# Layer norm of the last stage's first batch inside the attention, early raw weights, a third expert buffer, and a combine by tiles

## The edit

Expert weights get a third staging tile, so the first stage loads three pieces and later loads run three ahead; the rope results share one staging tile. The combine adds, normalizes and transposes tile by tile. SyncE, not ScalarE, issues the loads of wqc (in the combine), wvo and kvs (in the attention). The attention also normalizes and transposes batch 0 for the last FFN in the slots of its last batch, and from the 25th pair on loads the first group of the FFN's raw weights, two pieces of it into the xT tiles of batches 1 and 2. The FFN's layer norm starts at batch 1, whose transposes stand at its fourth group of columns instead of the third.

```diff
-    def __init__(self, sc, keep, tag, xn, psT, mv=None, rstd=None):
-        self.k, self.xn, self.psT = keep, xn, psT
+    def __init__(self, sc, keep, tag, xn, psT, mv=None, rstd=None, b0=0):
...
 
     def rows(self, nc, v, b, waits=True):
 
-        self.inverse(nc, v, b, b)
+        self.inverse(nc, v, b, b - self.b0)
         for n in range(NT):
-            if waits and b > 0:
-                v.wait_ge(self.s_xt, 4 * b - 3 + n)
+            if waits and b > self.b0:
+                v.wait_ge(self.s_xt, 4 * (b - self.b0) - 3 + n)
             nc.vector.tensor_scalar(self.xn[n][:, :], self.k.x[:, 4 * b + n, :], self.mv[:, n, 0:1],
                                     self.rstd[:, n:n + 1], ALU.subtract, ALU.mult).then_inc(self.s_xn, 1)
 
...
+        self.s_wqc = sc.sem("wqc_back")
...
-            sp.wait_ge(s_zero, 1)
+            sp.wait_ge(s_id, 1)
...
-                if h in (12, 13):
+                if h in (12, 13, 14):
                     expert_load(sp, e_raw, s_eraw, d["w13_e"], d["w2_e"], h - 12)
...
-    return ([sc.sb(f"e_raw{i}", [P, KD * HE]) for i in range(2)],
-            [sc.sem(f"e_raw_loaded{i}") for i in range(2)])
+    return ([sc.sb(f"e_raw{i}", [P, KD * HE]) for i in range(3)],
+            [sc.sem(f"e_raw_loaded{i}") for i in range(3)])
...
-            for n in range(2, 5):
-                sp.wait_ge(s_wlo, n - 1)
+            for n in range(3, 6):
+                sp.wait_ge(s_wlo, n - 2)
                 expert_load(sp, raw, s_raw, w13, w2, n)
...
-                src, hi = split_src(n % 2, m), split_dst(e, m, 0)
-                if n < 5:
-                    pool.wait_ge(s_raw[n % 2], 16 * (n // 2 + 1))
+                src, hi = split_src(m, m), split_dst(e, m, 0)
+                if e == 1:
+                    pool.wait_ge(s_raw[m], 32)
                 else:
-                    pool.wait_ge(s_next[n % 2], 16 * ((n - 3) // 2))
+                    pool.wait_ge(s_next[m], 16 * (e - 1))
                 nc.gpsimd.tensor_scalar(hi, src, SC, 1.0, ALU.mult, ALU.mult)
                 nc.gpsimd.tensor_scalar(src, src, SC, 1.0, ALU.mult, ALU.mult)
                 pool.drain()
                 nc.gpsimd.tensor_tensor(split_dst(e, m, 1), src, hi, ALU.subtract).then_inc(s_ready, 1)
-                if n + 2 < 3 * E:
+                if n + 3 < 3 * E:
                     pool.wait_ge(s_ready, n + 1)
-                    expert_load(pool, raw, s_next, w13, w2, n + 2)
+                    expert_load(pool, raw, s_next, w13, w2, n + 3)
...
-        raw, s_raw = first or ffn_raw(sc, tag, NJ)
+        early, s_early = first
+        raw, s_raw = ffn_raw(sc, tag, NJ)
...
-            ln = LayerNorm(sc, keep, "ln3", [sc.sb(f"ln3_xn{n}", [P, D]) for n in range(NT)], psD) if norm else None
+            ln = LayerNorm(sc, keep, "ln3", [sc.sb(f"ln3_xn{n}", [P, D]) for n in range(NT)], psD, b0=1) if norm else None
...
-                a.wait_ge(s_raw[m], 16 * g + 16)
-                nc.scalar.activation(split_dst(par, m)[:, 0, :], raw[m][:, :], ACT.Copy, scale=SC).then_inc(s_whi, 1)
+                if isinstance(g, int) and g == 0:
+                    a.wait_ge(s_early[m], 16)
+                else:
+                    a.wait_ge(s_raw[m], 16 * g)
+                src = early[m] if isinstance(g, int) and g == 0 else raw[m][:, :]
+                nc.scalar.activation(split_dst(par, m)[:, 0, :], src, ACT.Copy, scale=SC).then_inc(s_whi, 1)
 
             def split_lo(v, g, par, m):
                 v.wait_ge(s_whi, 3 * g + m + 1)
-                nc.vector.scalar_tensor_tensor(split_dst(par, m)[:, 1, :], raw[m][:, :], SC, split_dst(par, m)[:, 0, :],
+                src = early[m] if isinstance(g, int) and g == 0 else raw[m][:, :]
+                nc.vector.scalar_tensor_tensor(split_dst(par, m)[:, 1, :], src, SC, split_dst(par, m)[:, 0, :],
                                                ALU.mult, ALU.subtract).then_inc(s_wlo, 1)
...
             def _(a):
-                if norm:
-                    ln.root(nc, a, 0, 0)
                 for m in range(3):
                     split_hi(a, 0, 0, m)
-                if norm:
-                    ln.highs(nc, a, 0)
-                    ln.root(nc, a, 1, 1)
+                ln.root(nc, a, 1, 0)
...
-                                if ahead and b == 0 and j == 1:
+                                if ahead and b == 0 and j == 2:
                                     ln.highs(nc, a, 1)
-                                    ln.root(nc, a, 2, 2)
+                                    ln.root(nc, a, 2, 1)
...
             def _(v):
-                if norm:
-                    ln.stats(nc, v, 0)
-                    ln.rows(nc, v, 0)
                 for m in range(3):
                     split_lo(v, 0, 0, m)
-                if norm:
-                    ln.lows(nc, v, 0)
-                    ln.stats(nc, v, 1)
-                    ln.rows(nc, v, 1)
+                ln.stats(nc, v, 1)
+                ln.rows(nc, v, 1)
...
-                    if norm and isinstance(g, int) and g == 0:
-                        pe.wait_ge(ln.s_lo, 4 * b + 4)
+                    if norm and isinstance(g, int) and g == 0 and b > 0:
+                        pe.wait_ge(ln.s_lo, 4 * b)
                     for j in range(NJ):
                         n = u * NJ + j
                         q = (b * NJ + j) % 2
-                        if norm and isinstance(n, int) and n == 2:
+                        if norm and isinstance(n, int) and n == 3:
                             ln.transposes(nc, pe, 1)
                         if not (isinstance(n, int) and n < 2):
                             pe.wait_ge(s_h32, n - 1)
...
-                if norm:
-                    ln.transposes(nc, pe, 0)
                 up(0, 0, 0, 0)
                 pair(0, NG == 2)
...
             wqc_back(sp, keep, scratch, 0, 2, s_w)
+            wqc_back(sp, keep, scratch, 2, H // 2, keep.s_wqc)
             sp.wait_ge(s_w, 64)
...
-            ln.root(nc, a, 0, 0)
-            ln.highs(nc, a, 0)
+            for n in range(NT + 1):
+                if n < NT:
+                    a.wait_ge(s_var, n + 1)
+                    nc.scalar.activation(std[:, n:n + 1], mv[:, n, 1:2], ACT.Sqrt, bias=keep.eps[:, 0:1]).then_inc(s_std, 1)
+                if n > 0:
+                    a.wait_ge(s_xt, n)
+                    nc.scalar.activation(keep.xT[:, 0, :, 0, (n - 1) * P:n * P],
+                                         ps_T[n - 1][:, :].rearrange("p (k t) -> p k t", k=KD), ACT.Copy).then_inc(s_hi, 1)
 
         @block.vector
         def _(v):
+            def lower(n):
+                v.wait_ge(s_hi, n + 1)
+                nc.vector.tensor_tensor(keep.xT[:, 0, :, 1, n * P:(n + 1) * P],
+                                        ps_T[n][:, :].rearrange("p (k t) -> p k t", k=KD),
+                                        keep.xT[:, 0, :, 0, n * P:(n + 1) * P], ALU.subtract)
+
             for n in range(NT):
                 v.wait_ge(s_y[n], 32)
                 xs = keep.x[:, n, :]
                 for c in range(2):
                     nc.vector.scalar_tensor_tensor(xs, y[n][c][:, :], keep.gates[:, c, n:n + 1], xs, ALU.mult, ALU.add)
                     v.drain()
-            ln.stats(nc, v, 0)
-            ln.rows(nc, v, 0)
-            ln.lows(nc, v, 0)
+                nc.vector.bn_stats(st[:, n, :], xs)
+                v.drain()
+                nc.vector.bn_aggr(mv[:, n, :], st[:, n, :]).then_inc(s_var, 1)
+                v.wait_ge(s_std, n + 1)
+                nc.vector.reciprocal(rstd[:, n:n + 1], std[:, n:n + 1])
+                v.drain()
+                nc.vector.tensor_scalar(xn[n][:, :], xs, mv[:, n, 0:1], rstd[:, n:n + 1], ALU.subtract,
+                                        ALU.mult).then_inc(s_xn, 1)
+                if n > 0:
+                    lower(n - 1)
+            lower(NT - 1)
 
         @block.tensor
         def _(pe):
-            ln.transposes(nc, pe, 0)
-
-
-
-
-
-
-def stage_attention(nc, keep, scratch):
+            for n in range(NT):
+                pe.wait_ge(s_xn, n + 1)
+                for k in range(KD):
+                    last = nc.tensor.transpose(ps_T[n][:, k * P:(k + 1) * P], xn[n][:, k * P:(k + 1) * P], keep.ident[:, :])
+                last.then_inc(s_xt, 1)
+
+
+def stage_attention(nc, keep, scratch, early, s_early, w13, w2):
 
...
+        def coming(p, t, slots, last=False):
+
 
             b, k = p // HP, p % HP
-            return (b, slots.index((k, t))) if b < B - 1 and (k, t) in slots else None
+            return (b, slots.index((k, t))) if b < B - 1 + last and (k, t) in slots else None
...
+        @block.sync
+        def _(sp):
+            sp.dma_start(keep.wvo[:, :, :, :].rearrange("p h l n -> p h (l n)"),
+                         scratch.wvo[:, :, :].rearrange("h p n -> p h n")).then_inc(s_wvo, 16)
+            for b in range(1, B):
+                kvs_back(sp, keep, scratch, b, s_kvs)
+            sp.wait_ge(s_qps, (B - 1) * HP)
```

(87 more changed lines are left out.)

23 lines of the change are left out of this document (12 added, 11 removed).

## The program it belongs to

```python
x = x + _L0_xattn_ref(ctx_512, _layernorm(x), ...)   # blend of x with a sparse learned adjacency
x = x + _L0_ffn_ref(_layernorm(x), ...)              # 8 experts, 2 for each token, and a shared FFN
x = x + _L1_xattn_ref(_layernorm(x), ctx_512, ...)   # attention of 16 heads, latent keys with rope
x = x + _L1_ffn_ref(_layernorm(x), ...)              # gated FFN: 512 -> 2048 -> 512

def _L1_ffn_ref(x, w_gate, w_up, w_down):
    gate = jnp.einsum('bsd,hd->bsh', x, w_gate)
    up = jnp.einsum('bsd,hd->bsh', x, w_up)
    return jnp.einsum('bsh,dh->bsd', jax.nn.silu(gate) * up, w_down)
```

## Baseline

| what | before |
|---|---|
| median of 3 runs | 1862.2 us (1860.63 to 1864.72) |
| the profiled execution's own time | 1868.14 us |
| its span | 1866.4 us |
| TensorE matmul (PE) busy | 1685.9 us (90%) |
| VectorE (DVE) busy | 1075.2 us (58%) |
| ScalarE (ACT) busy | 697.6 us (37%) |
| GpSimd (POOL) busy | 477.6 us (26%) |
| mean granted TensorE clock | 0.95 |

### One profiled run, no edit

One profiled execution on the slowest core, in us unless ns is written; L12 is line 12 of the kernel. 1 busy time (PEld: TensorE's weight loads), 2 busy tenths in 40 slices (PEclk: granted clock), 3 DMA queues, 4 the chain that ended last, 5 costly groups with the idle time before them and its releaser, 6 DMA issues. The chain is left out here.

```text
span 1866.4 us, 28904 instructions
## 1 busy us (share of the span) xinstructions
PE 1685.9 (90%) x10260; PEld 837.4 (45%) x10261; DVE 1075.2 (58%) x2338; ACT 697.6 (37%) x1412; POOL 477.6 (26%) x538
## 2 busy tenths in 40 slices
PE   5599999499999547999999999999799999999999
PEld 2344444166566313444444444444344444444444
DVE  6888885122222247778888887777574333334332
ACT  5334433122222226666666666666331111111000
POOL 3010111577777414234223322222000000000000
PEclk7599999799999868999999999999999999999999
DMA  6353550545545450001000000000211000000001
GB/s 197 100 171 108 173 186 29 197 164 184 170 159 179 147 180 24 1 12 32 4 1 24 24 1 1 1 1 1 84 53 36 33 15 32 23 1 1 1 34 57
DMA packets 68426, 132.61 MB, mean 71 GB/s; under 512 B 15184, under 2 KB 25808, under 8 KB 66768
## 3 DMA queue, kind: packets, MB, share of 16 engines
q1 hardware_dynamic: 52976, 80.12, 12.9%
q0 software_dynamic: 11616, 43.52, 7.1%
q10 hardware_dynamic: 3712, 7.34, 1.1%
HBM read 88.75 MB, written 42.21 MB: 70 GB/s over the span
## 5 line engine op out<-in xcount | busy, mean ns | idle before, releaser
L1903 POOL TENSOR_SCALAR p<-p,rinv 128x512 f32<-128x512 f32 x256 | 184.7, 734 | 435.5 <-DVE rinv L2116 435.5
L2046 ACT ACTIVATE p<-psS,nmx 128x512 f32<-128x512 f32 x256 | 173.8, 683 | 137.2 <-DVE nmx L2120 137.1
L2125 DVE TENSOR_TENSOR pT<-psT,pT 128x512 f16<-128x512 f32 x256 | 174.7, 683 | 49.4 <-ACT pT L2039 49.3
L1606 ACT ACTIVATE f_silu<-f_psG 128x512 f32<-128x512 f32 x64 | 38.2, 597 | 398.1 <-PE f_psU L155 398.0
L1655 DVE SCALAR_TENSOR_TENSOR f_silu<-f_psU,f_silu 128x512 f32<-128x512 f32 x64 | 44.3, 691 | 218.2 <-ACT f_silu L1606 218.2
L2039 ACT ACTIVATE pT<-psT 128x512 f16<-128x512 f32 x256 | 138.9, 594 | 82.4 <-PE psT L1946 80.0
L2120 DVE TENSOR_REDUCE nmx<-psS 128x1 f32<-128x512 f32 x256 | 163.7, 681 | 3.9 <-PE psS L1932 1.9
L1919 PE MATMUL psQK<-xT_later,wqc 128*128 128x512 f16 x384 | 97.9, 393 | 14.6 <-DVE K L2101 14.6
L1932 PE MATMUL psS<-K,Q 64*128 64x512 f16 x768 | 106.4, 383 | 1.0 <-ACT p L2046 1.0
L1946 PE MATMUL psT<-ident,p 64*128 64x64 f32 x2048 | 91.9, 230 | 16.0 <-DVE pT L2125 16.0
L153 PE MATMUL f_psG<-xT_later,f_w 128*128 128x512 f16 x256 | 98.0, 383 | 9.0 <-DVE xT_later L133 9.0
(11 more groups left out here) (314 smaller groups left out, 3584.1 us busy)
## 6 DMA issues: line engine op xcount, KB each, us to landing
e_raw<-in_w_e POOLq DMA_DIRECT2D x19, 768.0 KB, 4.6
f_raw<-in_w SPq DMA_DIRECT2D x12, 1024.0 KB, 4.8
expert_inputs<-zeros SPq DMA_DIRECT2D x8, 1280.0 KB, 6.0
e_x<-expert_inputs SPq DMA_DIRECT2D x39, 256.0 KB, 3.0
expert_outputs<-e_y SPq DMA_DIRECT2D x39, 256.0 KB, 2.0
x<-in_x SPq DMA_DIRECT2D x4, 1024.0 KB, 7.1
r_wo<-in_woT SPq DMA_DIRECT2D x16, 256.0 KB, 3.2
r_wq<-in_wq SPq DMA_DIRECT2D x16, 256.0 KB, 3.0
```

The lines of the kernel that those rows point to most:

```text
L1903: nc.gpsimd.tensor_scalar(p32[n % 2][h][:, :], p32[n % 2][h][:, :], rinv[:, n % 2, h:h + 1], 1.0, ALU.mult, ALU.mult).then_inc(s_norm, 1)
L2046: nc.scalar.activation(p32[i][h][:, :], psS[h][:, :], ACT.Exp, bias=nmx[:, i, h:h + 1], accum_out=rsum[:, i, h:h + 1]).then_inc(s_exp, 1)
L2125: nc.vector.tensor_tensor(half_of(n, part, 1), turned_half(part), half_of(n, part, 0), ALU.subtract).then_inc(s_tlo, 1)
```

## Measured

Run time went down by 1.1%.

The kernel after the change takes 1844.99 us (median, 1839.89 to 1845.4); the kernel before, run beside it, takes 1863.46 us. The ratio is 0.9886, with a 95% interval of 0.9871 to 0.9901, which is 18.4 to 24.0 us of the time before; the two medians differ by 18.5 us, near the lower end of that. The profiled execution took 1844.95 us.

The account below looks back on a forecast made before the run. TensorE was taken to bound the kernel except at three stage starts, idle behind short serial chains. Experts -4, attention with combine -10, last FFN -8, cost inside the attention +4: from 1862.2 to 1844 us, between 1836 and 1853.

Parts of the forecast that it names:

- The experts: Experts' start: the split of the first expert's third piece, loaded a stage earlier, no longer waits 4.55 us; about 4 off.
- The copy of keys: Attention's start: with SyncE issuing the loads, ScalarE's first copy of keys starts near 664 instead of 675.97; 12 us off.
- The combine by tiles and the weights beside its gathers: Combine: tiling gives nothing; four round trips to ScalarE for the root and 1.5 MB of weights beside gathers add 2 us.
- The last FFN's start: Last FFN: without batch 0's norm, two splits release the first product near 1347.3, 10 us off; batch 2's norm costs 2.
- The norm inside the attention: Attention's last batch, bound by TensorE: 16 transposes and the waits for them cost 4 us with a table load.
- The slower end: Attention's start: 5.5 MB of SyncE loads delay gathers, VectorE stalls, TensorE's clock stays lower; 25 us lost, ending at 1869.
- the three gains: Starts of experts, attention and last FFN: about 4, 12 and 10 us off, before the costs set against them.

## Afterwards

### Why the forecast of 1844 us came so close, and which of its terms were off

The kernel is 18.5 us faster mainly because ScalarE no longer issues the attention's loads. That issue held ScalarE's list for about 13 us while the product that its first copy of keys waited for was long done. With these loads put back, and the rest of the change kept, the kernel took 1857.5 us against 1845.0; with only these loads moved, it took 1850.7 against 1863.9. Both ways the part is worth 12.5 to 13 us by the medians; the stretch up to that copy shrank by 10.9 and 10.5 us. The change also issues one of these loads, wqc, earlier, in the combine; no run left the loads late and changed the engine alone. But the copy's idle time ended with its own engine's issuing, 14.91 us, and that wait went.

The Trainium skill, page "DMA: Bandwidth & Descriptors", section "Issuing engines are not separate DMA queues", says that DMAs issued by several engines run on the same 16 DMA engines, and that spreading them saves only the issuing time, "which is usually small relative to the DMA itself". The traces agree: the first copy of keys starts earlier, while a load of kvs lands 10.3 us after its issue (median), 10.2 before. The issuing time was not small here: the issue of six loads lasted 12.83 us on ScalarE and 9.67 us on SyncE. The measurement decides, and the saving was about two thirds of the gain.

Point by point:

- **The experts, forecast -4.** The split of the first expert's third piece would no longer wait for its load. Shown: the start of that stage fell from 10.39 to 6.15 us, -4.2, in every run with the third buffer, and the kernel with this part alone was 4 us faster (1859.9 against 1863.9).
- **The copy of keys, forecast -12.** The copy would follow its product at once. Shown: it came 13.86 us after its product's start before, and 1.47 us after it now, -12.4.
- **The combine by tiles and the weights beside its gathers, forecast +2.** This term was mis-sized: from the combine's start to the keys' product the stretch went from 25.46 to 29.05 us, +3.6. The forecast named both reasons, four round trips to ScalarE for the root and 1.5 MB of weights beside the gathers, but its 2 us is what each of them costs alone. With the four tiles normalized together again and the weights still beside the gathers, the stretch took 27.2 us; by tiles with those weights out of the way it took 27.7; with both, 28.6 to 29.1 in three kernels. About 2.0 of the 3.6 lies behind the first addition (16.48 to 18.47 us), where the tiles cover the waits for gathers and pay round trips instead, and 1.6 ahead of it (8.65 to 10.27 us), which the forecast had not counted. The total could not tell the two forms of the combine apart (1842.5 and 1845.0 us).
- **The later first addition** stays open. It came 9.9 to 10.3 us after the stage's start in the three kernels that had both the tiles and the weights beside the gathers, and 8.7 to 9.5 us in those that had one of them or neither. So it comes with the two together; why is not shown.
- **The last FFN's start, forecast -10, with 2 given back later.** The first product would follow two splits of weights, about 7 us after the stage's start. Shown: 6.49 us after it, and counted from the last residual addition 7.49, from 17.84. With the raw weights loaded at the stage's start instead, the latter was 12.55. So the norm's move is worth 5.3 us of it when the weights are late, and the early weights 5.1 on top. Given back: 2.6 us, of which 2.2 is one wait of TensorE for batch 2's normalized rows. It comes from batch 1's transposes standing one group later: with them one group earlier the wait was gone and the rest of the stage took 509.5 us, against 509.2 in the kernel before.
- **The norm inside the attention, forecast +4.** This term was mis-sized as well: +3.1, of which 2.7 lies in the five pairs of heads with 12 of the 16 transposes. The forecast took the transposes' 3.68 us of the FFN's start, where the granted clock was 0.50; inside the attention it was 1.00, the 2.4 GHz level, and the 16 transposes took 2.4 us. Waits of TensorE for the transposed tiles added 1.0 us.
- **The slower end**, 5.5 MB of loads that delay the attention's first gathers, stall VectorE and leave TensorE at its lower clock for 25 us, did not come. The first two gathers of the attention ran beside the loads and landed after 7.2 us (median). In the kernel before, beside the loads issued by ScalarE, it was 7.0, and in neither kernel did VectorE wait for them. In the 80 us from the keys' product on, the granted clock averaged 0.85, against 0.78 before. What the moved loads cost came earlier, in the combine: the 1.5 MB of wqc beside its gathers, part of the 3.6 us above.

The sum of the terms was 18; the spans show 23.2 and the medians 18.5. As measured in the spans these terms add up to 17.7, so the close total owes something to luck: 1.6 us too little for the combine and 0.6 for what the FFN gives back stand against 0.9 too much for the norm and 1.0 too little for the three gains. Of what the spans show beyond the terms, 2.0 lies in the first stage, which differs by 3 us between executions of the same code; another 1.5 lies in the rest of the experts and 2.0 in the middle of the attention, where no run showed a cause. (The rest of the experts took 262.2 and 264.3 us in the two kernels with two staging tiles and 258.6 to 261.9 in the six with three, so the third tile may have a part in it; that is not shown.) By spans the norm's move, as made here, is nearly a draw: 5.3 off the FFN's start, 3.1 paid in the attention, 2.2 paid in the wait for batch 2. That wait belongs to the place of batch 1's transposes; one group earlier, the move keeps about 2 us by the spans, too little to show in the total (1842.8 against 1845.0 us). The 5.1 us of the early weights came on top; what they would be worth with the norm left in its place was not run.

### What to carry to other kernels

Look for "issue" as the end of a wait on an engine that computes: a long run of its own DMA instructions just ahead means that it is held by issuing, and here the same loads, issued by an idle engine, made the kernel 13 us faster. When a norm leaves a stage's start, read what it pays where it lands and what was waiting beside it: here the move as made paid back what it took (5.3 us off; 3.1 and 2.2 paid), and the gain came with the early weights. When two small costs sit in one serial stretch, as the round trips by tiles and the loads beside the gathers do in the combine, compare the whole stretch: behind the first addition they hid each other (18.47 us with both, 18.03 with the loads alone, 18.47 with the tiles alone), but up to the keys' product each alone cost about 2 us and both together over 3.

### What the runs showed of the hardware that was not expected

- Issuing is not free when loads pile up. Six kvs loads of 256 KB held ScalarE for 12.75 to 12.96 us behind 5.5 MB of wqc and wvo, and SyncE for 9.30 to 9.67 us behind 4 MB of wvo. The wqc load at the head of the same list on ScalarE took 0.40 us for 1.5 MB, and two kvs loads that head SyncE's list in the combine 0.80 us. That the loads ahead are the reason was not tested by a run.
- Gathers took longer to land beside loads of another queue. The DMA view of the kernel after, 630 to 662 us (out<-in, queue, kind, count, median us from issue to landing), has:

```profile
y<-expert_outputs,place_in_experts POOLq DMA_INDIRECT x8, 7.3
```

  Before it was 5.3 us, and with the loads moved and nothing else changed 6.6. In the other kernels without wqc's 1.5 MB beside the gathers it was 5.6 and 5.8, in those with it 6.7 to 7.3.
- A shorter idle time did not give a faster start. In the kernel before, TensorE stood idle for 8.99 us ahead of the last FFN's first product, in the kernel after for 7.52 us. The windows (from:to, length, busy us of PE, PEld, DVE, ACT, POOL with counts, granted clock, DMA share, GB/s) of the kernel after show the start at the 1.2 GHz level all the same; the last fence has the window of the kernel before:

```profile
1324.89:1331.38 6.49, 0.00 (x0) 0.00 (x1) 4.55 (x3) 6.47 (x4) 0.00 (x0) 0.61 0.14 33
1331.38:1336.40 5.02, 5.02 (x12) 1.79 (x13) 4.91 (x9) 0.32 (x2) 0.00 (x0) 0.50 1.09 387
1336.40:1341.00 4.60, 4.60 (x22) 2.10 (x21) 3.07 (x7) 2.17 (x3) 0.00 (x0) 0.98 0.54 221
```

```profile
1357.16:1362.20 5.04, 5.04 (x13) 1.82 (x14) 4.53 (x13) 1.58 (x2) 0.00 (x0) 0.51 0.35 148
```

The first 5.0 us of the products ran at 0.50, then 0.98. In the kernel before, the first 5.04 us ran at 0.51, though it had 16 transposes ahead of its idle time. So the slow start of a few us was paid in both, and moving the transposes away did not add to it. With the raw weights loaded late the idle time was 12.60 us and the first 4.96 us ran at 0.65.
